# Gate logits as a first output times the gate plus gate columns behind the value projection, in a kernel of two attention layers and a mixture of experts

## The chip, the cores and the metric

The kernel runs on the 8 cores of one Trainium2 chip, two of 16 images on each core; nothing is exchanged between cores. The metric is the device time in microseconds of the slowest core. PE is TensorE, DVE is VectorE, ACT is ScalarE, POOL is GpSimd, SP is SyncE.

## The reference, cut to what matters

For each image of 1024 tokens with 64 channels:

```python
x = x + nin(attention(q, k, v of group_norm(x)), wo, bo)     # first layer, full softmax over 1024 tokens
t1 = tokens(x)
t2 = t1 + causal_attention(layernorm(t1), Wq, Wk, Wv)        # second layer
u = layernorm(t2)
probs = softmax(u @ gate_w.T + gate_b, over tokens)          # 32 experts
topv, topi = top_k(probs over tokens, 8)                     # 8 tokens for each expert
pooled = sum over k of u[topi] * topv
out = t2 + scatter_add(topi, expert_mlp(pooled) * topv)
```

All is float32. The gate matrix is centred over channels in the kernel, so that the logits of a token are `(t2 @ gate) * rstd` with the layer norm's `rstd`: the mean drops out. Before the gate values are used, the logits are turned so that an expert of an image is a partition and the 1024 tokens lie along it; two top-8 searches over 512 tokens each come first.

## The kernel before

Six phases of attention follow each other: layer 1 of image 0 and of image 1, then layer 2 of image 0 for its even and its odd token tiles (halves a = 0 and 1), then the same for image 1. A phase works in units: PE makes a bank of scores (`score`, two matmuls, L877 and L879, in layer 2 with a mask, L875), ACT the exponential (L1136) into one of four buffers, and PE multiplies two units at a time with the values (`values`, L898). Two score banks alternate. DVE and POOL add the exponentials up (`add_rows`, L563); DVE also takes row maxima of the next phases' scores (`piece`, PE L852, DVE L1489 and L1492), three banks in a ring. At the end of a phase ACT copies the values out (L1145), PE sums the rows (`f1.rs`, `f2.rs`, L761), DVE takes their transpose and reciprocal (L1385, L1391), PE projects by the value matrix (`f1.out`, `f2.out`, L783, into the one bank `proj_ps`), DVE multiplies with the reciprocal (L1399) and adds the layer's input (L1405). This gives t1 (layer 1) and t2 (layer 2). Then come the statistic of the layer norm (`l2.stat`: L1411, L1415, L1418 on DVE and a power on POOL, L1219) and the norm itself.

The gate before: `gc` (L786 and L1428) makes the centred gate. When t2 of a half is there, PE transposes it (`moe.pairs` for the whole of image 0, `moe.tr` for a half of image 1), ACT copies the result to `ut`, PE multiplies with the gate (`moe.both`, `moe.lg`), and DVE multiplies with rstd into `by_token` (L1441, L1448). `moe.tn` transposes the logits (L828), DVE searches the top 8 of each half (L1455). What follows, from there to the end, is the choice of tokens, the experts' matmuls and the output.

The order is written out by hand. Every engine walks through the same numbered slots (`for slot in range(SLOTS)`), 16 slots a unit, and in each slot issues what the tables put there: `VALUE_SLOTS`, `PIECE_SLOTS`, `ADD_SLOTS` (with `VECTOR_ADDS`, the additions that DVE does), `COPY_SLOTS`, and `SIDES` for all named steps, which `LATER` shifts for single engines. An engine works strictly in this order, and waits on semaphores. The steps that share the bank `fin_ps` wait for each other in the order of `SIDES` through one counter, `fin_step`. Names end in the half (`f2.out1`), and the second part of a key is the image.

## Time and profile before

| | |
|---|---|
| median of 3 runs | 150.33 us (148.96 to 150.9) |
| the profiled execution | 150.33 us |
| its spans, 8 cores | 145.4 to 148.5 us, slowest core 3 |
| busy in the span, core 3 | PE 134.3, DVE 99.3, ACT 65.5, POOL 57.2 us |
| granted clock, mean of a core | 0.928 to 0.988 |
| chain that ended last, by engine | PE 60%, DVE 13%, issue 9%, POOL 6%, ACT 5%, DMA 4% |

A span runs from the first to the last instruction of a core. Busy time of PE contains modelled ends of matmuls, so PE's starts say more than its share. A granted clock of 1.00 is 2.4 GHz, one of 0.50 is 1.2 GHz.

### The profile page before, as it was taken

The numbers are of one execution on the slowest core, as the hardware profiler recorded it, in microseconds if no ns is written. First come the engines' busy times: TensorE is split into PE (matmuls) and PEld (weight loads), VectorE is DVE, ScalarE is ACT, GpSimd is POOL, SyncE is SP. The second block draws the span as 40 slices with busy tenths as digits, with TensorE's granted clock in tenths as the row PEclk, the third lists the DMA queues.
The fourth block names the chain that finished last, engine by engine and source line by source line (L and its number), as shares of the span: only waits on it lengthen the run. The fifth ranks groups of instructions, "written<-read, shape, count | busy, mean of one in ns | idle before, by whom it ended". The sixth has DMA issues, their size and how long they took to land.

```text
span 148.5 us, 2758 instructions; the slowest of 8 cores (145.4 to 148.5 us)
## 1 busy us (share of the span) xinstructions
PE 134.3 (90%) x976; PEld 84.2 (57%) x976; DVE 99.3 (67%) x302; ACT 65.5 (44%) x130; POOL 57.2 (39%) x61
## 2 busy tenths in 40 slices
PE   7589799789999998999999989999999998988991
PEld 7466567454545254344446344674466666978690
DVE  0575896999998526994768983679955375494021
ACT  1726515634543244359634558336446241154211
POOL 6053740033543930446791062092352328910000
PEclk9955956999999999999999999999999996599998
DMA  4869992000000000000000000000000000000005
GB/s 150 171 214 331 322 304 117 0 0 0 0 4 0 0 0 2 0 0 0 4 0 0 2 0 4 0 2 0 4 0 0 0 7 0 0 0 0 4 4 144
DMA packets 3344, 6.66 MB, mean 45 GB/s; under 512 B 762, under 2 KB 2554, under 8 KB 3074
## 3 DMA queue, kind: packets, MB, share of 16 engines
q1 hardware_dynamic: 2178, 5.77, 12.1%
q10 hardware_dynamic: 1152, 0.71, 2.1%
q8 instruction: 8, 0.13, 0.4%
q14 instruction: 6, 0.05, 0.1%
HBM read 5.95 MB, written 0.52 MB: 44 GB/s over the span
## 4 chain that ended last, share of the span: by engine, by line
PE 60%; DVE 13%; issue 9%; POOL 6%; ACT 5%; DMA 4%; ACTq 0%; POOLq 0%; DVEq 0%
PE values_out L898 11%; PE maxima_in L852 8%; PE scores L877 7%; DVE maxima L1492 5%; PE scores L879 5%; DMA masks_f<-in_shape_masks 4%; POOL prob_sum L590 3%; PE proj_ps L783 3%; ACT probs L1136 3%; POOL ln_rstd L1219 2%; PE fin_ps L761 2%; DVE prob_sum L590 2%; PE fin_ps L835 1%; PE proj_ps L1024 1%; PE scores L1007 1%
## 5 line engine op out<-in xcount | busy, mean ns | idle before, releaser
L1136 ACT ACTIVATE probs<-scores 128x512 f32<-128x512 f32 (+3 forms) x62 | 31.3, 517 | 31.4 <-PE scores L879 28.3
L1492 DVE TENSOR_REDUCE maxima<-maxima_in 128x1 f32<-128x512 f32 (+3 forms) x46 | 27.3, 614 | 5.7 <-PE maxima_in L852 5.5
L590 POOL TENSOR_TENSOR prob_sum<-prob_sum,probs 128x1024 f32<-128x1024 f32 (+2 forms) x11 | 22.2, 2020 | 17.0 <-DVE prob_sum L590 8.8
L877 PE MATMUL scores<-queries_lo,keys_hi 72*128 72x512 f32 (+3 forms) x62 | 26.1, 422 | 1.2 <-DVE queries_lo L1479 0.6
L852 PE MATMUL maxima_in<-keys,queries 128*128 128x512 f32 (+3 forms) x62 | 23.0, 412 | 2.1 <-DVE maxima L1492 1.9
L879 PE MATMUL scores<-queries,keys 128*128 128x512 f32 (+3 forms) x62 | 22.5, 363 | 0.0
L877 PEld LDWEIGHTS scores<-queries_lo,keys_hi 72*128 72x128 f32 x62 | 12.0, 193 | 12.9 <-ACT probs L1136 9.1
L852 PEld LDWEIGHTS maxima_in<-keys,queries 128*128 128x128 f32 x62 | 11.6, 199 | 12.2 <-issue 9.3
L1219 POOL TENSOR_TENSOR ln_rstd<-ln_var,minus_half 128x4 f32<-128x4 f32 (+1 forms) x6 | 8.5, 1422 | 24.7 <-DVE ln_var L1418 17.8
L898 PE MATMUL values_out<-probs,x_sb 128*64 128x512 f32 x64 | 17.0, 616 | 0.3 <-ACT probs L1136 0.2
L879 PEld LDWEIGHTS scores<-queries,keys 128*128 128x128 f32 x62 | 12.0, 193 | 0.7
L898 PE MATMUL values_out<-probs,normed 128*64 128x512 f32 (+3 forms) x60 | 12.0, 453 | 0.4 <-ACT probs L1136 0.2
L905 PE MATMUL values_out<-warm 128*128 128x128 bf16 x102 | 8.7, 261 | 1.0 <-DVE warm L1494 1.0
L905 PEld LDWEIGHTS values_out<-warm 128*128 128x128 bf16 x102 | 8.1, 122 | 1.1 <-DVE warm L1494 1.0
L1489 DVE CUSTOM_DVE_ANT_0 masked<-maxima_in,mask_q 128x128 f32<-128x128 f32 (+3 forms) x16 | 7.7, 483 | 1.6 <-PE maxima_in L852 1.6
L1145 ACT COPY out_raw<-values_out 128x512 f32<-128x512 f32 x6 | 3.5, 587 | 8.9 <-PE values_out L898 8.9
L1236 POOL TENSOR_TENSOR x_bias<-x_sb,bias_full 128x512 f32<-128x512 f32 x2 | 2.6, 1276 | 11.8 <-DVE bias_full L1363 11.8
L1479 DVE TENSOR_TENSOR queries_lo<-fin_ps,block_rows_sb 8x512 fp32r<-8x512 f32 x6 | 4.1, 689 | 4.1 <-PE fin_ps L835 4.0
L898 PEld LDWEIGHTS values_out<-probs,x_sb 128*64 128x64 f32 x64 | 3.3, 135 | 5.7 <-issue 3.2
L614 POOL TENSOR_SCALAR u_all<-t_all,ln_mv,ln_rstd 128x64 f32<-128x64 f32 x9 | 5.1, 580 | 1.2 <-DVE ln_shift L1423 1.0
L590 DVE TENSOR_TENSOR prob_sum<-prob_sum,probs 128x1024 f32<-128x1024 f32 (+1 forms) x5 | 5.3, 1057 | 0.3 <-ACT probs L1136 0.2
L898 PEld LDWEIGHTS values_out<-probs,normed 128*64 128x64 f32 x60 | 3.2, 134 | 3.3 <-issue 1.7
(220 smaller groups left out, 217.0 us busy)
## 6 DMA issues: line engine op xcount, KB each, us to landing
...
channel_consts<-in_by_channel ACTq DMA_DIRECT2D x1, 176.5 KB, 6.5
...
```

The lines of the kernel that those rows point to most:

```text
L590: ins = ops.tensor_tensor(view(total[:, :]), view(base[:, :]), view(new), ALU.add)
L614: ins = ops.tensor_scalar(dst[:, t, :], src[:, t, :], ln_mv[:, t, 0:1], ln_rstd[:, t:t + 1], ALU.subtract, ALU.mult)
L783: mm = pe.matmul(proj_ps[:, j * width:(j + 1) * width], out_raw[:, j * P:(j + 1) * P], weights, start=True, stop=True)
L852: pe.matmul(maxima_in[:, p % NM, 0:w * P], queries[s][n][:, c * P:(c + 1) * P], keys[s][n][:, h * HALF:h * HALF + w * P], start=True, stop ...
L877: pe.matmul(bank, keys_hi[s][n][:, key_cols(t)], queries_lo[s][n][:, columns], start=not masked, stop=False, skip_group_check=masked)
L879: pe.matmul(bank, keys[s][n][:, key_cols(t)], queries[s][n][:, columns], start=False, stop=True, skip_group_check=masked).then_inc(scores_ ...
L898: mm = pe.matmul(values_out[part * C:(part + 1) * C, j0 * P:HALF], v_sb[:, t, :], probs[:, i % NP, lo:hi], start=i == 0, stop=i == last[pa ...
L905: pe.matmul(values_out[:, 0:P], warm[:, :], warm[:, :], start=True, stop=True)
L1136: nc.scalar.activation(probs[:, i % NP, lo:hi], scores[:, (PHASE_START[d] // GRAIN + u) % NST, 0:hi - lo], ACT.Exp, scale=SCALE).then_inc( ...
L1219: T.tensor_tensor(of_half(ln_rstd[:, :], a), of_half(ln_var[:, :], a), of_half(minus_half[:, :], a), ALU.pow).then_inc(norm_step, 1)
L1489: V.tensor_tensor_reduce(masked[:, p % NM, 0:w * P], maxima_in[:, p % NM, 0:w * P], mask_q[:, HALF - w * P:], 1.0, NEG_HUGE, ALU.add, ALU. ...
L1492: V.reduce_max(maxima[s][:, c, h:h + 1], maxima_in[:, p % NM, 0:w * P], AX.X).then_inc(maxima_taken, 1)
```

## The change

The product with the gate is split: `t2 @ gate = t1 @ gate + recip * (values @ Wv.T @ gate)`. For this

- `gv`, a new step behind `gc`, multiplies the value matrix with the gate on PE and puts the result behind the value matrix (`wv_gate`, 64 + 32 columns); the constants get another copy of the value matrix, 64 columns.
- `f2.out` now has 96 columns a tile: `proj_ps` holds the projected values and the gate columns.
- `t1.tr` and `t1.lg`, new steps in the middle of the attention, transpose t1 of an image on PE, copy it to `ut` on ACT, multiply with the gate on PE and copy the result to `t1_gate` on ACT.
- `moe.gt`, four small DVE instructions a half, reads the gate columns from `proj_ps`, multiplies with the reciprocal of the row sums and adds `t1_gate`. `f2.out` of the next half waits for it (`gate_taken`), since it writes the same bank.
- `moe.pairs`, `moe.both`, `moe.tr` and the matmuls of `moe.lg` are removed. The multiplication with rstd stays on DVE in four halves; that of image 1's first half is done by ACT in four instructions.
- All tables of the order are new. Beside what the diff shows: two pieces of maxima move behind the first scores of the next phase for layer 2, the row product `r1b` of image 1 moves from DVE to ACT, `p1.low0` and `p1.low1` move behind some pieces of the first phase, and DVE's norms of t1 take the tile that POOL had.

```diff
@@ tables @@
 SIDES = {
...
-    ("f1.rs", 0): 274, ("f1.out", 0): 274, ("gc", 0): 330, ("l1.stat", 0): 340, ("l1.norm", 0): 369,
...
-    ("f2.out0", 1): 929, ("moe.pairs", 0): 930, ("moe.both", 0): 945, ("l2.stat0", 1): 975, ("moe.tr0", 1): 979,
-    ("f2.rs1", 1): 983, ("f2.out1", 1): 986, ("moe.lg0", 1): 995, ("moe.tr1", 1): 998, ("l2.stat1", 1): 1000,
-    ("moe.lg1", 1): 1001, ("l2.norm0", 1): 1002, ("moe.tn0", 1): 1003, ("moe.tn1", 1): 1005, ("l2.norm1", 1): 1015,
...
+    0): 286, ("f1.out", 0): 286, ("gc", 0): 322, ("gv", 0): 325, ("l1.stat", 0): 338, ("t1.tr", 0): 341, ("t1.lg",
...
+    0): 603, ("r2b", 0): 610, ("l1.norm", 1): 614, ("p2.tr", 1): 645, ("p2.qa", 1): 673, ("p2.qb", 1): 676, ("f2.rs0",
+    0): 707, ("m2a", 1): 726, ("moe.gt0", 0): 735, ("r2a", 1): 740, ("f2.out0", 0): 740, ("l2.stat0", 0): 759,
+    ("f2.rs1", 0): 785, ("m2b", 1): 822, ("moe.lg0", 0): 831, ("r2b", 1): 834, ("f2.out1", 0): 834, ("l2.norm0",
+    0): 835, ("l2.stat1", 0): 879, ("moe.gt1", 0): 885, ("moe.lg1", 0): 891, ("l2.norm1", 0): 892, ("f2.rs0", 1): 918,
+    ("f2.out0", 1): 918, ("l2.stat0", 1): 974, ("f2.rs1", 1): 975, ("moe.gt0", 1): 983, ("f2.out1", 1): 987,
+    ("moe.lg0", 1): 989, ("l2.stat1", 1): 997, ("moe.gt1", 1): 1000, ("moe.tn0", 1): 1003, ("moe.lg1", 1): 1008,
+    ("moe.tn1", 1): 1010, ("l2.norm0", 1): 1013, ("l2.norm1", 1): 1021,
 }
 LATER = {
...
-        ("moe.lg0", 1): 6, ("moe.lg1", 1): 4, ("moe.tn0", 1): 5, ("moe.tn1", 1): 5,
+        ("f2.out0", 1): 35, ("f2.out1", 1): 5, ("moe.tn0", 1): 4, ("moe.tn1", 1): 7,
...
 VALUE_SLOTS = [
-    [113, 146, 178, 210, 241, 243, 245, 246],
-    [337, 353, 369, 385, 418, 450, 482, 500],
-    [545, 577, 609, 611],
-    [657, 706, 738, 740],
-    [801, 817, 849, 850],
-    [929, 945, 961, 980],
+    [113, 113, 193, 193, 210, 242, 244, 246],
+    [337, 370, 370, 401, 430, 450, 482, 500],
+    [564, 593, 612, 612],
+    [665, 706, 739, 739],
+    [849, 850, 850, 853],
+    [964, 964, 977, 977],
 ]
 ADD_SLOTS = [
-    [0, 96, 125, 160, 185, 209, 241, 249],
-    [0, 362, 378, 417, 428, 453, 484, 498],
-    [0, 609, 0, 0],
-    [0, 715, 737, 743],
-    [0, 820, 850, 870],
-    [0, 932, 962, 974],
+    [0, 72, 103, 140, 185, 195, 215, 217],
+    [0, 378, 398, 418, 427, 467, 481, 498],
+    [0, 611, 0, 0],
+    [0, 713, 735, 762],
+    [0, 848, 855, 912],
+    [0, 928, 965, 971],
 ]
-VECTOR_ADDS = [[1, 3, 5], [1, 2, 3], [1], [], [1], [1, 3]]
+VECTOR_ADDS = [[1, 5, 6], [1, 2, 3], [1], [2], [1, 3], [2, 3]]
...
-COPY_SLOTS = [241, 497, 609, 737, 849, 977]
+COPY_SLOTS = [247, 497, 609, 767, 853, 982]
+BIAS_SLOTS = [110, 0]
+HIDDEN_SLOT = 1007
...
-FILL = {53: 14}
+FILL = {53: 19}
...
-    "gc": ["mm", "gc"],
+    "gc": ["mm", "gc"], "gv": ["mm", "gv"], "t1.tr": ["tr", "ut"], "t1.lg": ["mm", "g"],
+SCALED_BY_ACT = ("moe.lg0", B - 1)
...
-                  "wv_t": C, "wo": C, "a_wq": C, "a_wk": C, "a_wv_t": C, "gate_t": E, "bv": 1}
+                  "wv_t": C, "wo": C, "a_wq": C, "a_wk": C, "a_wv_t": C, "gate_t": E, "a_wv": C, "bv": 1}
...
     def result_tiles(a):
-        width = NT * C if a is None else NJ * C
-        return proj_ps[:, 0:width].rearrange("p (t c) -> p t c", c=C)
+        if a is None:
+            return proj_ps[:, 0:NT * C].rearrange("p (t c) -> p t c", c=C)
+        return proj_ps[:, 0:NJ * (C + E)].rearrange("p (t c) -> p t c", c=C + E)[:, :, 0:C]
+
+    def result_gates():
+        return proj_ps[:, 0:NJ * (C + E)].rearrange("p (t c) -> p t c", c=C + E)[:, :, C:]
...
@@ PE @@
                     pe.wait_ge(proj_step, done("proj_step", "p2.qb", B - 1, "lo"))
+                    pe.wait_ge(fin_step, done("fin_step", "gv", 0, "gv"))
+                    if (n, a) != (0, 0):
+                        pe.wait_ge(gate_taken, set_of(n, a) - 1)
                     if PHASES[d - 1][0] == 2:
                         pe.wait_ge(fin_step, done("fin_step", f"f2.out{PHASES[d - 1][2]}", PHASES[d - 1][1], "sc"))
 
-                weights, width = (w_scaled[n][:, :], P) if s == 1 else (const("a_wv_t"), C)
+                weights, width = (w_scaled[n][:, :], P) if s == 1 else (wv_gate[:, :], C + E)
                 for j in range(NJ):
                     mm = pe.matmul(proj_ps[:, j * width:(j + 1) * width], out_raw[:, j * P:(j + 1) * P], weights,
                                    start=True, stop=True)
...
-            elif name == "moe.pairs":
+            elif name == "gv":
+
+                step("mm")
+                for part in (first, second):
+                    mm = pe.matmul(fin_ps[part, 0:E], const("a_wv", first), gate_pair[first, 0, :], start=True, stop=True)
+                mm.then_inc(fin_step, 1)
+            elif name == "t1.tr":
+
+                step("tr")
+                pe.wait_ge(fin_step, done("fin_step", "f1.out", n, "t"))
+                transposes(fin_ps, t1[n]).then_inc(fin_step, 1)
+            elif name == "t1.lg":
+
+                step("mm")
+                for j in range(NJ):
+                    mm = pe.matmul(fin_ps[:, j * 2 * E:(j + 1) * 2 * E], ut[:, j * P:(j + 1) * P],
+                                   gate_pair[:, :, :].rearrange("c a e -> c (a e)"), start=True, stop=True)
+                mm.then_inc(fin_step, 1)
...
-            elif stem == "moe.tr":
...
-                for j in range(NJ):
-                    mm = pe.transpose(maxima_in[0:C, a, j * P:(j + 1) * P], t2[n][:, 2 * j + a, :], ident_f)
-                mm.then_inc(raw_turned, 1)
-            elif stem == "moe.lg":
-
-                pe.wait_ge(raw_copied, set_of(n, a))
-                if a:
-                    pe.wait_ge(exp_done, done("exp_done", len(PHASES) - 1, len(UNITS[-1]) - 1))
-                else:
-                    pe.wait_ge(logits_scaled, set_of(n, a) - 1)
-                part = (first, second)[a]
-                for j in range(NJ):
-                    mm = pe.matmul(logits_of(n, a)[:, j * E:(j + 1) * E], ut[part, j * P:(j + 1) * P],
-                                   gate_pair[part, a, :], start=True, stop=True)
-                mm.then_inc(logits_made, 1)
...
@@ ACT @@
-            elif name == "moe.pairs":
-                act.wait_ge(raw_turned, set_of(n, None))
-                nc.scalar.copy(ut[:, :], maxima_in[:, 0, :]).then_inc(raw_copied, 1)
-            elif stem == "moe.tr":
-                act.wait_ge(raw_turned, set_of(n, a))
-                act.wait_ge(logits_made, set_of(n - 1, a))
-                nc.scalar.copy(ut[(first, second)[a], :], maxima_in[0:C, a, :]).then_inc(raw_copied, 1)
+            elif name == "t1.tr":
+                act.wait_ge(fin_step, done("fin_step", name, n, "tr"))
+                nc.scalar.copy(ut[:, :], fin_ps[:, :]).then_inc(fin_step, 1)
+            elif (name, n) == SCALED_BY_ACT:
+                act.wait_ge(norm_step, done("norm_step", f"l2.stat{a}", n, "rs"))
+                act.wait_ge(gate_taken, set_of(n, a))
+                act.wait_ge(logits_scaled, set_of(n, a) - 1)
+                for q in tiles_of(a):
+                    ins = nc.scalar.activation(image_columns(by_token[:, q, :], n),
+                                               raw_logits[:, q, :].rearrange("p (r x) -> p r x", r=R), ACT.Copy,
+                                               scale=ln_rstd[:, q:q + 1])
+                ins.then_inc(logits_scaled, 1)
+            elif name == "t1.lg":
+                act.wait_ge(fin_step, done("fin_step", name, n, "mm"))
+                nc.scalar.copy(t1_gate[n][:, :, :].rearrange("p t e -> p (t e)"), fin_ps[:, 0:NT * E]).then_inc(fin_step, 1)
...
@@ DVE @@
-            elif name == "moe.both":
-                dve.wait_ge(norm_step, done("norm_step", "l2.stat1", n, "rs"))
-                dve.wait_ge(logits_made, set_of(n, None))
-                V.tensor_tensor(by_token[:, :, :].rearrange("p t (r x) -> p t r x", r=R)[:, :, :, n * QUADS:(n + 1) * QUADS],
-                                logits_of(n, None).rearrange("p (t r q) -> p t r q", t=NT, r=R),
-                                ln_rstd[:, :].unsqueeze(2).unsqueeze(3).to_broadcast([P, NT, R, QUADS]),
-                                ALU.mult).then_inc(logits_scaled, 1)
-            elif stem == "moe.lg":
+            elif name == "gv":
+                V.tensor_copy(wv_gate[:, 0:C], const("a_wv_t"))
+                step("gv")
+                V.tensor_copy(wv_gate[:, C:], fin_ps[:, 0:E]).then_inc(fin_step, 1)
+            elif stem == "moe.gt":
+                dve.wait_ge(out_ready, 1 + phase_index(2, n, a))
+                if n:
+                    dve.wait_ge(logits_scaled, set_of(n - 1, a))
+                dve.wait_ge(fin_step, done("fin_step", "t1.lg", n, "g"))
+                for j in range(NJ):
+                    q = 2 * j + a
+                    ins = V.scalar_tensor_tensor(out=raw_logits[:, q, :], in0=result_gates()[:, j, :], scalar=recip[:, q:q + 1],
+                                                 in1=t1_gate[n][:, q, :], op0=ALU.mult, op1=ALU.add)
+                ins.then_inc(gate_taken, 1)
+            elif stem == "moe.lg" and (name, n) != SCALED_BY_ACT:
                 dve.wait_ge(norm_step, done("norm_step", f"l2.stat{a}", n, "rs"))
-                dve.wait_ge(logits_made, set_of(n, a))
+                dve.wait_ge(gate_taken, set_of(n, a))
+                if (n, a) == (1, 1):
+                    dve.wait_ge(logits_scaled, set_of(n, a) - 1)
                 V.tensor_tensor(by_token[:, a:NT - 1 + a:2, :].rearrange("p j (r x) -> p j r x", r=R)[:, :, :, n * QUADS:(n + 1) * QUADS],
-                                logits_of(n, a).rearrange("p (j r q) -> p j r q", j=NJ, r=R),
+                                raw_logits[:, a:NT - 1 + a:2, :].rearrange("p j (r q) -> p j r q", r=R),
                                 of_half(ln_rstd[:, :], a).unsqueeze(2).unsqueeze(3).to_broadcast([P, NJ, R, QUADS]),
                                 ALU.mult).then_inc(logits_scaled, 1)
```

## Rows read from the trace of the kernel before

**Rows 1.** Span and mean granted clock of three cores

```profile
core 0: 147.9 us, clock 0.942
core 1: 145.4 us, clock 0.977
core 3: 148.5 us, clock 0.928
```

**Rows 2.** Core 3 by stretches: busy (instructions) of PE, PEld, DVE, ACT, POOL; PEclk; DMA; GB/s

```profile
24.00:36.00 12.00, 10.04 (x49) 6.46 (x48) 10.40 (x21) 5.52 (x10) 2.55 (x2) 0.97 0.03 13
...
46.00:72.00 26.00, 25.22 (x117) 10.80 (x116) 16.55 (x46) 12.83 (x23) 12.01 (x6) 1.00 0.00 0
81.00:88.00 7.00, 6.21 (x35) 2.82 (x33) 6.26 (x29) 3.44 (x8) 1.76 (x1) 1.00 0.00 1
95.00:102.20 7.20, 6.84 (x79) 4.73 (x77) 5.90 (x25) 2.93 (x9) 4.55 (x5) 1.00 0.00 1
```

**Rows 3.** PE in order of time, core 3, layer 1 of image 1: start, us, what

```profile
58.58 0.41 PE L790 MATMUL fin_ps<-channel_consts,ones_f 64*128 64x32 f32 x2 [0.17 <-DVE t L1405]
58.91 0.50 PE L877 MATMUL scores<-queries_lo,keys_hi 72*128 72x512 f32 x1
...
61.26 1.08 PE L898 MATMUL values_out<-probs,x_sb 128*64 128x512 f32 x4
...
62.94 1.08 PE L898 MATMUL values_out<-probs,x_sb 128*64 128x512 f32 x4
```

**Rows 4.** Core 0, from the last exponential to the searches, engine by engine

```profile
122.84 0.97 PEld L783 LDWEIGHTS proj_ps<-channel_consts,out_raw 128*128 128x128 f32 x8 [0.38 <-ACT out_raw L1145]
...
121.31 0.43 DVE L590 TENSOR_TENSOR prob_sum<-prob_sum,probs 128x256 f32<-128x256 f32 x1 [0.22 <-ACT probs L1136]
...
123.15 0.18 DVE L1391 RECIPROCAL recip<-row_sum 128x4 f32<-128x4 f32 x1
...
127.42 0.29 DVE L1448 TENSOR_TENSOR by_token<-scores,ln_rstd 128x128 f32<-128x128 f32 x1 [1.09 <-PE scores L821]
127.93 1.29 DVE L1455 MAX8 top_halves<-maxima_in 128x8 f32<-128x512 f32 x2 [0.23 <-PE maxima_in L828]
...
121.00 0.28 ACT L1136 ACTIVATE probs<-scores 128x128 f32<-128x128 f32 x1 [0.61 <-PE scores L879]
...
126.20 1.01 POOL L1219 TENSOR_TENSOR ln_rstd<-ln_var,minus_half 128x4 f32<-128x4 f32 x1 [0.48 <-DVE ln_var L1418]
```

**Rows 5.** Core 3, the last projection and the second search

```profile
121.59 1.10 PE L783 MATMUL proj_ps<-channel_consts,out_raw 128*128 128x64 f32 x8
...
129.20 0.70 DVE L1455 MAX8 top_halves<-maxima_in 128x8 f32<-128x512 f32 x1 [0.15 <-PE maxima_in L828]
```

**Rows 6.** Core 3 by stretches, behind the last projection

```profile
125.00:127.00 2.00, 1.65 (x8) 1.65 (x8) 0.08 (x1) 0.30 (x1) 1.90 (x3) 0.50 0.00 0
```

**Rows 7.** DVE in order of time, core 3, the centring of the gate

```profile
59.02 0.41 DVE L1433 SCALAR_TENSOR_TENSOR gate_pair<-fin_ps,channel_consts 64x32 f32<-64x32 f32 x2 [0.50 <-PE fin_ps L790]
```

**Rows 8.** PE in order of time, core 3, the last phase

```profile
115.69 0.66 PE L678 MATMUL maxima_in<-masks_f,t_all 128*128 128x128 f32 x4
116.18 0.22 PE L875 MATMUL scores<-mask_k,ident_b 128*128 128x128 bf16 x1
...
117.41 1.10 PE L801 MATMUL maxima_in<-gate_pair,ut 128*128 128x64 f32 x8
118.33 0.31 PE L877 MATMUL scores<-queries_lo,keys_hi 72*128 72x128 f32 x1
...
119.94 0.60 PE L810 MATMUL maxima_in<-masks_f,t_all 128*64 128x128 f32 x4 [0.22 <-issue]
120.47 0.44 PE L898 MATMUL values_out<-probs,normed 128*64 128x128 f32 x4
```

**Rows 9.** PE in order of time, core 3, the first layer's output projection

```profile
54.55 1.05 PE L783 MATMUL proj_ps<-w_scaled,out_raw 128*128 128x128 f32 x8
```

**Rows 10.** DMA issues: what, queue, KB each, us to landing

```profile
channel_consts<-in_by_channel ACTq DMA_DIRECT2D x1, 176.5 KB, 6.5
```

71 lines of the change are left out of this document (34 added, 37 removed), and 30 rows, old and new, of tables (LATER, PIECE_SLOTS, SIDES).

## The prediction

> **What bounds the kernel now.** I read the span of every core first, then the busy time by stretches, then the chain of work that ended last, and then PE, DVE, ACT and POOL in order of time around the edits. The slowest core needs 148.5 us and the quickest 145.4 [rows 1]. That execution took 150.33 us, which is also the median of the three runs, so 1.83 us lie around the span, and I add them at the end.
>
> From 46 to 72 us PE is busy for 25.22 of 26 us [rows 2]. Its matmul ends are modelled, so I look at starts: from one value group to the next are 1.68 us, and they hold one score pair and one value group with nothing waiting between [rows 3]. What PE gets to do in addition there should move the end. From 81 to 88 us 0.79 us of PE are idle, from 24 to 36 us 1.96 us [rows 2].
>
> Behind the last exponential a chain begins that alternates between the engines. I call its end E, the start of the last value projection T0, and the end of the second top-8 search M. Core 0 has E at 121.28, T0 at 122.84 and M at 129.22 [rows 4]. From M to the end of its span there are 18.7 us, on core 3 there are 18.6 (M at 129.90) [rows 1, 5]; the change edits no work there. T0 to M takes 6.38 us on core 0 and 8.31 on core 3. Core 3 had the lower clock there (0.50, so 1.2 GHz) after a full clock [rows 6].
>
> **What the removed branch is worth.** In this chain the transposes of t2, their copy and the gate matmul of the last half go away. On core 0 the statistic's power on POOL ends at 127.21, and the product that needs both starts at 127.42, released by the gate matmul [rows 4]. So the two branches end 0.2 us apart: where the clock is full, the removal alone gives 0.2 us. Only on a core like core 3 is the removed branch the longer one.
>
> **What PE gets in addition.** Image 0: gv waits for the two gc instructions of DVE, which end at 59.43, while PE was free at 58.91 [rows 3, 7]: 0.52 us, since the order puts gv ahead of the next scores. Its matmuls: gc's two take 0.33 us [rows 3], gv has four, so 0.33 to 0.66, and I take 0.4. Four transposes of t1 cost 0.49 (115.69 to 116.18), the gate matmuls 0.92 (117.41 to 118.33) [rows 8]. Together 2.33 us. The 0.78 us that are idle from 46 to 72 can hide none or all of that amount; I take 0.4 and get +1.93. ACT's copies, one of them ahead of an exponential, lie beside, as ACT works only 12.83 of these 26 us [rows 2]. Image 1: 1.41 us, less the 0.79 idle from 81 to 88: +0.62.
>
> The wider value projection I cost at nothing: eight instructions with 128 columns took 1.05 us, with 64 columns 1.10 [rows 5, 9], so the weights set the pace. Did the columns set it, 96 of them would cost half of 1.10 more, and 128 would have cost twice.
>
> **What PE loses ahead of E.** The three removed steps cost 0.49, 0.92 and 0.53 (119.94 to 120.47) [rows 8]: -1.94 us.
>
> **DVE.** One reading of gate columns is four small instructions. The nearest row is gc's 0.20 each [rows 7], a lower bound is a quarter of the 0.43 us that one 128x256 instruction takes [rows 4], an upper one that time for each; I take 0.2, so 0.8 us a half. The one of image 0's first half, and an addition of 0.43 that moves from POOL to DVE, now stand among the masked maxima, a stretch in which DVE has 1.30 us idle [rows 2]. Between 0 and 1.2 us can show; I take 0.3. The moves of value groups behind the last scores of a phase, two maxima pieces behind the next scores, a row product from DVE to ACT and the first additions I take at zero, with 0.4 us either way: PE has the same number of matmuls there. The 32 KB more of constants ride on a load of 176.5 KB that lands in 6.5 us [rows 10], long before use; by size they cost 1.2 us if that cover were gone.
>
> E therefore moves by 1.93 + 0.62 + 0.3 - 1.94 = +0.9 us.
>
> **The new wait.** The last projection writes the bank that the image's first half still holds, so it now waits for the second-to-last reading of gate columns. In DVE's new order that reading stands behind the last addition, the whole statistic of the first half, and the transpose and reciprocal of the sums. On core 0 those run from 121.31 to 123.33, so to E + 2.05 [rows 4]. The reading makes it E + 2.85, and PE starts at about E + 2.96. Before it started at E + 1.56, released by ACT's copy [rows 4]. That is +1.4 us (+1.0 to +2.3 by the bounds above). Queued behind this wait on PE are the projection, both transposes of logits and the last token sums; the scaling, the statistic and the next reading on DVE wait for that projection.
>
> **From T0 to M after.** The power starts at T0 + 3.36 [rows 4]; beside it DVE reads the last gate columns to T0 + 4.1. Then comes the first search, 0.70 us [rows 5], which the order puts ahead of the product: 4.8. The product takes 0.29 [rows 4]: 5.1. Transposes, 0.49 as above with 0.1 of handover, and the second search of 0.70: 6.4 to 6.5. A core with full clock gets 0.1 us slower than before. Core 3 loses its slow gate matmuls, which gives back 1.4 (8.31 to about 6.9, transposes still at 1.2 GHz).
>
> **The sum.** Core 0: 147.9 + 0.9 + 1.4 + 0.1 = 150.3. Core 3: 148.5 + 0.9 + 1.4 - 1.4 = 149.4. The slowest decides: 150.3 + 1.83 = 152.1 us, 1.2% above the 150.33 of before. With all low ends of the single terms at once (all idle time used, the moves at -0.4, the wait at +1.0) it is 150.5; with all high ends (no idle time used, 0.66 for gv, 1.2 on DVE, +0.4, a wait of +2.3) it is 155.0. The high ends hardly come together, so the forecast's own range is 150.5 to 153.8.
>
> **Rivals.**
> First, on the other side: PE's busy time is no full load, and the added transposes and gate matmuls run in gaps that the trace doesn't separate. For it: weight loads fill only 10.80 of the 26 us [rows 2]. Against it: the even 1.68 us. Then the 2.55 us don't show: core 0 gets 147.75, the time is 149.6. From 1.8 us hidden on, the kernel isn't slower. The Trainium skill, page "Perfetto Trace Analysis", section "Identifying the Most-Contended Engine", speaks for this rival: a high matmul share is a poor sign of how near TensorE is to its limit, and the share of the weight loads a better one. By that rule the sum would be 149.6 and not 152.1; I hold with the starts.
>
> Second: the order laid anew fills the beginning. PE's 1.96 idle us from 24 to 36 [rows 2] come from DVE's row of reductions and projections; the new order mixes them differently. For it: the idle time is there. Against it: DVE has the same list to do before the row of maxima is there, and is busy 10.40 of the 12 us. All of it gone: 150.1.
>
> Third: two of these together, or one with the clock. Core 1 has 2.5 us less than core 0 [rows 1]. The first two together give 147.6; with a better clock on the slowest cores, 145 to 147.3.
>
> Fourth: the thinned tail costs clock. Between the last sums and the last transposes PE would have 1.1 us of projection and one set of transposes in over 6 us. Core 3's clock was at 1.2 GHz behind its own last projection [rows 6]. If the lower clock now reaches past M, the transposes of gates and the token matmuls run at it. Core 3's T0 to M, 8.31 against 6.38, bounds what such a stretch costs: up to 1.9 us; with 0.8 to 1.9 the time is 152.9 to 154.0. Also for it speaks the Trainium skill, page "TensorE: Matmul & The Clock Gate", section "Part 1: The HAM clock gate": the throttled clock is the resting state, and only activity lifts it; by that, 154.0 rather than 152.1.
>
> **Chances.** Forecast (150.5 to 153.8) 0.36, first rival alone 0.14, second alone 0.07, third 0.18, fourth 0.25. The likeliest gives 152.1. About 2%, so 147.3 and 153.3 us, is what a measurement of this kernel can tell from no change. Below 147.3 lies the third case, 0.18; above 153.3 lie 0.16 of the fourth and 0.08 of the forecast, 0.24; between them 0.58. The range 147.0 to 154.4 leaves out some 0.15 below and 0.05 above.
>
> **What would show it.** Right: PE idle for about 1.8 us ahead of the last projection, released by a small DVE instruction with the row sums' reciprocal as a factor; about half a us idle behind gc; E about 0.9 us later; M - T0 near 6.5 us on every core. Wrong: the last projection still released by ACT's copy, or E earlier than before, which would mean that the added PE work is hidden or the order gained elsewhere. A clock of 0.5 behind M would be the fourth rival.

## The result, and the profile after

| | before | changed |
|---|---|---|
| median of five runs | 150.33 us (148.96 to 151.39) | 157.71 us (155.73 to 159.35) |
| the profiled execution | 150.33 us | 156.08 us |
| its slowest core, median of its cores | 148.5, 147.8 us | 154.2, 151.4 us |

The ratio is 1.039 (95% interval 1.031 to 1.046): slower, where 152.1 us and a range of 147.0 to 154.4 had been forecast. Medians stand over all runs; the ratios leave out runs in which one die was disturbed.

Three of the cores after (span and mean granted clock; against [rows 1]):

```profile
core 0: 154.2 us, clock 0.923
core 1: 152.6 us, clock 0.922
core 4: 150.0 us, clock 0.966
```

Two things have to be told apart: what every core loses, and what only the slowest loses. For the first I cut the attention at the start of each phase's first exponential. These are the rows of ACT on core 4 of the changed kernel (start, us, what; the first number is the cut):

```profile
22.71 1.19 ACT L1143 ACTIVATE probs<-scores 128x512 f32<-128x512 f32 x2
...
80.95 0.60 ACT L1143 ACTIVATE probs<-scores 128x512 f32<-128x512 f32 x1 [1.66 <-PE scores L878]
...
90.70 1.06 ACT L1143 ACTIVATE probs<-scores 128x512 f32<-128x512 f32 x2
...
105.00 0.60 ACT L1143 ACTIVATE probs<-scores 128x512 f32<-128x512 f32 x1 [0.92 <-PE scores L878]
...
114.09 1.12 ACT L1143 ACTIVATE probs<-scores 128x512 f32<-128x512 f32 x2 [0.17 <-PE scores L878]
...
121.31 0.28 ACT L1143 ACTIVATE probs<-scores 128x128 f32<-128x128 f32 x1 [1.68 <-PE scores L878]
```

E is 121.31 + 0.28 = 121.59. In the kernel before, the five starts of phases lie on its core 4 at 23.90, 79.98, 88.03, 101.84 and 110.01, and E at 118.88. Cut in this way, the stretches of one kernel agree on cores with full clock, mostly within 0.2 us, so they can be compared across kernels one by one. Medians over those cores, in us ("both layer 1" is the two phases of the first layer; the later columns are experiments 2 to 4 below; * marks that no core had full clock there, so the median of all):

| stretch | before | changed | new gates, old order | old gates, new order | no t1 terms |
|---|---|---|---|---|---|
| both layer 1 | 56.10 | 58.36 | 58.18 | 56.67 | 57.16 |
| layer 2, image 0, first half | 8.05 | 9.75 | 10.25 | 8.56 | 8.56 |
| layer 2, image 0, second half | 13.80 | 14.31 | 13.81 | 14.31 | 14.33 |
| layer 2, image 1, first half | 8.17 | 9.08 | 8.20 | 8.14 | 9.07 |
| layer 2, image 1, second half, to E | 8.87 | 7.50 | 7.52 | 8.38 | 7.49 |
| E to T0 | 1.56 | 2.94 | 2.94 | 1.55 | 2.91 |
| T0 to M | 6.39 | 7.17* | 6.96* | 6.39 | 6.69* |
| M to the end | 18.67 | 18.85* | 19.08* | 18.66 | 20.32* |

The first five rows sum to 94.99 before and 99.00 after: up to E the changed kernel is 4.0 us longer, not 0.9. A part doesn't reach the end in this pair of executions, as the first exponentials start 1.7 us earlier (median over the cores 24.7 before, 23.0 after). That is no gain of the order: in the kernels run here the first exponential ends between 22.3 and 27.1 us in the old order and between 22.3 and 26.8 in the new one. It goes with the gates instead. The median start over the cores is 24.2 to 24.7 us in the three kernels with the old gates (the kernel before, experiments 3 and 10) and 22.6 to 23.5 in the thirteen with the new ones, in either order. Already PE's first matmul that waits for the load of the masks starts at a median of 6.6 to 6.9 us in the former and of 5.6 to 6.3 in the latter; why that load lands earlier wasn't tried.

Within a kernel the cores lie up to 4.3 us apart, and the latest go with the clock: in the sixteen kernels, ten cores had a granted clock of 0.50 for 17 us ahead of their first exponential, and it starts on them at 25.66 to 26.52 us; on no other core is it later than 25.41.

The tail on core 0, beside [rows 4] (all engines, in order of time):

```profile
124.83 0.28 ACT L1143 ACTIVATE probs<-scores 128x128 f32<-128x128 f32 x1 [1.69 <-PE scores L878]
...
126.60 0.31 DVE L1392 STREAM_TRANSPOSE row_sum<-fin_ps 128x128 f32<-128x128 f32 x1
...
126.94 0.18 DVE L1398 RECIPROCAL recip<-row_sum 128x4 f32<-128x4 f32 x1
127.06 0.73 DVE L1456 SCALAR_TENSOR_TENSOR raw_logits<-proj_ps,recip,t_gate 128x32 f32<-128x32 f32 x4
...
128.04 1.56 PE L796 MATMUL proj_ps<-wv_gate,out_raw 128*128 128x96 f32 x8 [1.73 <-DVE raw_logits L1456]
129.39 1.06 PE L827 MATMUL maxima_in<-masks_f,by_token 128*128 128x128 f32 x4
...
132.36 0.69 DVE L1471 MAX8 top_halves<-maxima_in 128x8 f32<-128x512 f32 x1
132.97 0.27 DVE L1464 TENSOR_TENSOR by_token<-raw_logits,ln_rstd 128x128 f32<-128x128 f32 x1
...
133.39 1.09 PE L827 MATMUL maxima_in<-masks_f,by_token 128*128 128x128 f32 x4 [2.93 <-DVE by_token L1464]
...
134.51 0.70 DVE L1471 MAX8 top_halves<-maxima_in 128x8 f32<-128x512 f32 x1 [1.27 <-PE maxima_in L827]
```

The last projection waits 1.73 us for the reading of gate columns, T0 - E is 128.04 - 125.11 = 2.93 us, and M is 135.21. The projection and the two transposes run slowly (1.56, 1.06 and 1.09 us; with full clock, in experiment 6, 1.10, 0.62 and 0.63). All eight cores fall to a granted clock of 0.50 here; before, three kept it until after M.

And the middle of the attention on core 0, the step gv (PE and DVE in order of time), with two lines by stretches under it (length, then busy time of PE, PEld, DVE, ACT and POOL; clock; DMA):

```profile
56.18 0.41 DVE L1440 SCALAR_TENSOR_TENSOR gate_pair<-fin_ps,channel_consts 64x32 f32<-64x32 f32 x2 [0.50 <-PE fin_ps L803]
...
56.64 0.30 PE L808 MATMUL fin_ps<-gate_pair,channel_consts 64*64 64x32 f32 x4 [0.50 <-DVE gate_pair L1440]
56.88 0.80 PE L876 MATMUL scores<-queries_lo,keys_hi 72*128 72x512 f32 x1
...
57.00:67.00 10.00, 10.00 (x28) 4.90 (x30) 7.33 (x29) 3.19 (x6) 2.67 (x1) 0.50 0.01 2
...
129.00:138.00 9.00, 6.07 (x43) 5.63 (x43) 6.59 (x24) 2.41 (x4) 6.20 (x10) 0.50 0.00 1
```

PE waits half a us for DVE between gc and gv, and from the next scores on the clock of this core is 0.50 for ten us. It takes 62.76 us for both phases of layer 1, 4.4 us more than a core with full clock. That makes core 0 the slowest, although it starts first of all; the next slowest, core 1, has 152.6 us.

### The profile page after: what moved, and what is told of

It reads as the page before. It is cut to its first block and busy times, and to the rows that moved or that the text cites. A ratio compares the mean times of both kernels' runs of the same rounds, so it can differ in the third digit from the quotient of the medians.

```text
span 154.2 us, 2780 instructions; the slowest of 8 cores (150.0 to 154.2 us)
## 1 busy us (share of the span) xinstructions
PE 134.7 (87%) x973; PEld 84.1 (55%) x973; DVE 103.9 (67%) x321; ACT 66.2 (43%) x139; POOL 55.5 (36%) x59
## 2 busy tenths in 40 slices
DMA packets 3344, 6.69 MB, mean 43 GB/s; under 512 B 762, under 2 KB 2554, under 8 KB 3074
## 5 line engine op out<-in xcount | busy, mean ns | idle before, releaser
L1143 ACT ACTIVATE probs<-scores 128x512 f32<-128x512 f32 (+3 forms) x62 | 30.5, 516 | 31.0 <-PE scores L878 26.6
L1508 DVE TENSOR_REDUCE maxima<-maxima_in 128x1 f32<-128x512 f32 (+3 forms) x46 | 27.1, 615 | 4.3 <-PE maxima_in L851 4.0
L600 POOL TENSOR_TENSOR prob_sum<-prob_sum,probs 128x1024 f32<-128x1024 f32 (+1 forms) x9 | 19.7, 2186 | 22.5 <-ACT probs L1143 14.2
L851 PE MATMUL maxima_in<-keys,queries 128*128 128x512 f32 (+3 forms) x62 | 22.4, 408 | 2.4 <-DVE maxima L1508 1.4
L897 PE MATMUL values_out<-probs,x_sb 128*64 128x512 f32 x64 | 18.7, 683 | 0.1
L897 PE MATMUL values_out<-probs,normed 128*64 128x512 f32 (+3 forms) x60 | 10.8, 445 | 0.8 <-ACT probs L1143 0.8
L904 PE MATMUL values_out<-warm 128*128 128x128 bf16 x102 | 9.8, 279 | 1.0 <-DVE warm L1510 1.0
L904 PEld LDWEIGHTS values_out<-warm 128*128 128x128 bf16 x102 | 9.2, 132 | 1.1 <-DVE warm L1510 1.0
L600 DVE TENSOR_TENSOR prob_sum<-prob_sum,probs 128x1024 f32<-128x1024 f32 (+2 forms) x7 | 6.7, 954 | 2.6 <-POOL prob_sum L600 1.9
L796 PE MATMUL proj_ps<-wv_gate,out_raw 128*128 128x96 f32 x32 | 4.8, 297 | 2.0 <-DVE raw_logits L1456 2.0
L1373 DVE TENSOR_TENSOR keys<-proj_ps,keys 64x512 fp32r<-64x512 f32 x2 | 1.4, 684 | 7.2 <-ACT keys L1079 7.2
```

Of the source, the lines that this page charges most:

```text
L600: ins = ops.tensor_tensor(view(total[:, :]), view(base[:, :]), view(new), ALU.add)
L796: mm = pe.matmul(proj_ps[:, j * width:(j + 1) * width], out_raw[:, j * P:(j + 1) * P], weights, start=True, stop=True)
L851: pe.matmul(maxima_in[:, p % NM, 0:w * P], queries[s][n][:, c * P:(c + 1) * P], keys[s][n][:, h * HALF:h * HALF + w * P], start=True, stop ...
L897: mm = pe.matmul(values_out[part * C:(part + 1) * C, j0 * P:HALF], v_sb[:, t, :], probs[:, i % NP, lo:hi], start=i == 0, stop=i == last[pa ...
L904: pe.matmul(values_out[:, 0:P], warm[:, :], warm[:, :], start=True, stop=True)
L1143: nc.scalar.activation(probs[:, i % NP, lo:hi], scores[:, (PHASE_START[d] // GRAIN + u) % NST, 0:hi - lo], ACT.Exp, scale=SCALE).then_inc( ...
```

## Experiments

The working theory after these rows: the wait ahead of the last projection is as forecast; added PE work, and the order itself, cost more than forecast; and the new gaps cost clock. The rivals stand in the expectations.

**1. The reading of image 1's first half moved ahead** (DVE only):

```diff
 LATER["dve"]
+        ("moe.gt0", 1): -29,
```

> The changed kernel with one step moved: DVE reads the gate columns of image 1's first half right behind the scaling and bias addition of that half, ahead of the last two row-sum additions and of the statistic; nothing else is edited. Theory A (the last projection waits for the bank that this reading frees): the idle 1.73 us of PE ahead of the last projection go, the projection is released by ACT's copy again, T0 - E falls from 2.93 to about 1.5 us, and the end comes 1.4 us earlier, with up to 0.5 us more because a shorter tail also loses less clock: about 155.5 to 156.3 against the 157.7 of the changed kernel, ratio to the kernel before 1.03. Theory B (the tail is paced by DVE's own list, which has the same four instructions either way): T0 moves but M and the end stay, 157 to 158. Theory C (the four readings ahead of the additions delay E): E later by 0.7 us, half of the gain lost.

Measured: 154.47 us, 1.034 of before (1.020 to 1.048). T0 - E is 1.67 us. The projection follows the row sums with no wait (PE on core 0, in order of time, with E at 122.19):

```profile
123.28 0.64 PE L771 MATMUL fin_ps<-prob_sum,ones_f 128*32 128x128 f32 x16 [0.60 <-issue]
123.86 1.13 PE L796 MATMUL proj_ps<-wv_gate,out_raw 128*128 128x96 f32 x8
```

All stretches up to E stay within 0.03 us of the changed kernel. So the wait is that of the bank, it costs 1.27 us, and the four readings delay nothing where they stand now: theory A by the stretches; B and C fall. The time came out below all three numbers, and its interval overlaps that of the changed kernel, so it adds nothing to this.

**2. The new gates in the old order.** All tables of the kernel before, and for the new steps:

```diff
 SIDES (tables of the kernel before)
+    ("gv", 0): 333, ("t1.tr", 0): 341, ("t1.lg", 0): 361, ("t1.tr", 1): 557, ("t1.lg", 1): 558,
+    ("moe.gt0", 0): 795, ("moe.lg0", 0): 861, ("moe.gt1", 0): 862, ("moe.lg1", 0): 912, ("moe.gt0", 1): 990,
+    ("moe.lg0", 1): 995, ("moe.gt1", 1): 1001, ("moe.lg1", 1): 1005,
```

> The changed kernel's computation (wider projection, gate columns, t1 branch) issued in the order of the kernel before: all tables of slots and engine choices of before, the new steps at slots next to those of the changed kernel, the reading of image 1's first half still behind the statistic and the reciprocal (so the new wait stays). Theory A (the new order costs nothing net; the added work and the wait cost all): E and the end as in the changed kernel, 156 to 158. Theory B (the order itself costs, 0.5 us in the second phase of image 0 and 0.9 us in the first phase of image 1, where a row of maxima and the normalizations got behind additions on DVE): E about 1.4 us earlier than in the changed kernel, on a core with full clock at about 120.2 instead of 121.6, and 1.4 us less in time, 155 to 156.5. T0 - E stays near 2.9 by both.

Measured: 154.74 us, 1.027 (1.010 to 1.043). The sum up to E is 97.96 us, 1.0 less than in the changed kernel. The 0.5 and 0.9 us of theory B are both gone (13.81 and 8.20); image 0's first half of layer 2 got 0.5 longer instead. That is theory B by the stretches, with 1.0 us where 1.4 had been expected.

**3. The old gates in the new order.** The kernel before with all tables of the changed one; `moe.pairs`, `moe.both`, `moe.tr` and `moe.lg` keep their slots.

> The kernel before, with its own gate branch, issued in the changed kernel's order (all its tables; the steps that only the kernel before has keep their slots). Theory A (the order is neutral, 0 +- 0.4 us): within 0.5 us of the kernel before, 150 to 151. Theory B (the order costs 1.4 us in the phases behind image 1's transposes): E 1.0 to 1.5 us later than in the kernel before, 151.3 to 152. A gain of 1 us at the beginning, which the changed kernel shows on its first exponential (23.3 against 24.4 on cores with full clock) would have to be gone by the second phase (53.6 against 53.8) in both.

Measured: 152.85 us, 1.017 (1.005 to 1.029). The sum up to E is 96.06, so the order alone costs 1.1 us, as theory B has it: 0.57 in layer 1, 0.5 in each half of image 0's layer 2, nothing in the next, and it gains 0.49 in the last. For the second half of image 0 the trace of the changed kernel shows where (DVE on core 4):

```profile
95.18 0.68 DVE L1385 TENSOR_TENSOR queries_lo<-proj_ps,queries 64x512 fp32r<-64x512 f32 x1 [1.45 <-ACT queries L1088]
96.44 0.29 DVE L1505 CUSTOM_DVE_ANT_0 masked<-maxima_in,mask_q 128x128 f32<-128x128 f32 x1 [0.57 <-PE maxima_in L851]
96.65 0.08 DVE L1505 DVE_READ_ACCUMULATOR2_ANT maxima<- 128x1 f32 x1
96.65 0.68 DVE L1385 TENSOR_TENSOR queries_lo<-fin_ps,queries 64x512 fp32r<-64x512 f32 x1
```

A masked maximum that waits for PE now stands between the two low parts of the queries, and the row sums, which need the bank of the second, come 2.36 us after the first low part (97.54) instead of 1.71. A piece moved by one place holds up a bank two steps on.

**4. Without the t1 branch.** Left out: for both images the transposes of t1, the gate matmuls and both copies; the readings add a constant, so the logits lack that term.

```diff
-    ("t1.tr", 0), ("t1.lg", 0), ("t1.tr", 1), ("t1.lg", 1) in SIDES and LATER
-                                                 in1=t1_gate[n][:, q, :], ...
+                                                 in1=const("gate_t")[:, 0:E], ...
```

> The changed kernel without the t1 branch: for both images the four transposes of t1, ACT's copy, the gate matmuls of t1 and ACT's second copy are left out, and the readings add a constant in their place, so the logits lack the term t1 times gate. gc, gv, the wider projection, the readings and the order stay. Theory A (what the trace of the changed kernel shows: on full clock the second phase of image 0's attention got 1.3 us longer, of which 0.5 us belong to gv, and the first phase of image 1's chain 1.7 us longer): E earlier by 0.8 + 1.7 = 2.5 us, 155.2. Theory B (the sums of the prediction, with idle time absorbing part): 1.0 + 0.6 = 1.6 us earlier, 156.1. Theory C (PE's added work is hidden): no change, 157.7. The wait ahead of the last projection stays at 1.7 us in each.

Measured: 1.20 us less in layer 1 and 1.19 in image 0's first half of layer 2, 2.39 together, all other stretches to T0 equal. The sum is near theory A's 2.5, though not its split of 0.8 and 1.7; theory C falls, as PE's added work isn't hidden. The time, 159.75 us, can't be read for this: 1.5 us came up behind M in the profiled execution of 153.77, and the executions spread up to 160.76. PE stands still within 13 equal idle matmuls (PE on core 3):

```profile
142.71 0.40 PE L902 MATMUL values_out<-warm 128*128 128x128 bf16 x4
144.16 0.68 PE L902 MATMUL values_out<-warm 128*128 128x128 bf16 x9 [1.05 <-issue]
```

**5. gv and the product of image 0's first half later:**

```diff
 SIDES / LATER
-    ("t1.tr", 0): 341, ("t1.lg", 0): 361,   pe ("gv", 0): 10
+    ("t1.tr", 0): 353, ("t1.lg", 0): 369,   pe ("gv", 0): 14,   dve ("gv", 0): 15, ("moe.lg0", 0): 38
```

> The changed kernel with two steps moved in its order. First, gv's four matmuls stand behind the next scores and value group instead of directly behind gc, DVE's two copies for gv behind the statistic, and the t1 transposes and gate matmuls of image 0 one score group later. Second, DVE's product of image 0's first-half logits stands behind the maxima row and the scaling of the other half instead of ahead of two additions and that row. Theory A: the first takes away the half us that PE waits between gc and gv (the second phase from 28.02 to about 27.5 us), the second gives the 0.9 us of the first phase of image 1 back (9.09 to about 8.2 us); E 1.4 us earlier behind the first exponential, 98.4 to 97.0, and the time from 157.7 to about 156; with gv's gap gone no core shows a granted clock of 0.5 between 56 and 67 us. Theory B (those waits are slack that something else fills): the two phases stay within 0.2 us, 157 to 158.

Measured: 154.03 us, 1.026 (1.017 to 1.036). The stretches don't bear theory A out: layer 1 went from 58.36 to 58.28, not by half a us, and the 0.66 us won in image 1's first half (9.08 to 8.42) were given back by half in the next (7.50 to 7.84). Together 0.4 us. But no core falls to 0.50 behind gc, while all still do around T0. The interval of the time still overlaps that of the changed kernel.

**6. The tail filled:**

```diff
-FILL = {53: 19}
+FILL = {53: 19, 986: 20, 1004: 45}
```

> The changed kernel with idle matmuls of the warm kind in the tail, 20 between the last row sums and the last projection (in the 1.7 us that PE waits there) and 45 between the two transposes of logits; nothing else. Theory A (the thinned tail costs clock): no core falls to a clock of 0.5 there, the last projection goes from 1.56 back to about 1.1 us, T0 to M from 7.2 to 6.5 and M to the end from 18.85 to 18.65: 0.9 us earlier, about 156.8. Theory B (the clock falls there for another reason, or the fills only delay the transposes): T0 to M stays at 7 or grows, no gain. T0 - E stays at 2.95 by both.

Measured: 156.72 us, 1.038 (1.028 to 1.048). All eight cores keep the full clock from E to M; T0 to M is 6.25 us on every one, M to the end 18.62 where the clock stays full (PE on core 0):

```profile
126.38 1.10 PE L796 MATMUL proj_ps<-wv_gate,out_raw 128*128 128x96 f32 x8 [0.47 <-DVE raw_logits L1456]
127.32 0.62 PE L827 MATMUL maxima_in<-masks_f,by_token 128*128 128x128 f32 x4
127.77 2.68 PE L913 MATMUL values_out<-warm 128*128 128x128 bf16 x45
131.27 0.63 PE L827 MATMUL maxima_in<-masks_f,by_token 128*128 128x128 f32 x4 [0.82 <-DVE by_token L1464]
```

The mechanism of theory A is there with 1.1 us; the time didn't fall. In this execution four cores had the other drop, from 58 to 60 us on; one of them, core 2, took 62.52 us for layer 1 and is the slowest.

**7 and 8. Old order, both repairs, then with fills.** Experiment 2 with the reading at 957 instead of 990, gv behind the next score and value group, t1 of image 0 at 354 and 370; then

```diff
-FILL = {53: 14}
+FILL = {53: 14, 990: 18, 1004: 22}
```

> The changed kernel's computation in the order of the kernel before (as in the second experiment), with the reading of image 1's first half right behind its scaling and addition and with gv, DVE's copies for it and the t1 steps of image 0 behind the next score and value group. Theory A (added PE work, the reading's place and the order are separate terms that add): from the first exponential to E 96.9 us (97.4 of the second experiment less 0.5), T0 - E 1.6, T0 to M 6.7, so about 2.0 us less than the second experiment, 152.5 to 153; still slower than the kernel before, since the t1 branch and gv on PE cost 2.9 us there and the removed branch gives back 1.35. Theory B (without the order's loss and the wait the branch removed at the end wins): 149 to 150.

> The kernel of the run before this one, with 18 idle matmuls between the last projection and the first transpose of logits and 22 between the two transposes. Theory A: the tail keeps its clock, T0 to M 6.4 and M to the end 18.65, 0.4 us less than without the fills: 152.2. Theory B (the fills delay the transposes, or the clock falls anyway): 152.5 to 153.5.

Measured: 151.28 us, 1.005 (1.000 to 1.010), and 150.84, 1.002 (0.997 to 1.006). Layer 1 57.65 (0.53 less than in experiment 2), T0 - E 1.52, T0 to M 6.74 without and 6.29 with fills. No core drops in the middle in either. The stretches add up as theory A has them; the time of the first came out 1.2 us under its number, between the two theories, which fits with the middle drops that left with the gap. Of the 3.9% of the changed kernel none that can be measured is left. Up to E the filled kernel is still 2.4 us longer than the kernel before (97.44 against 94.99). On the median core two things make up for that: a start that is 1.8 us earlier, as in all kernels with the new gates, and 1.0 us from T0 to M. The fills by themselves bring nothing measurable in time, 1.005 to 1.002. Three of the filled kernel's cores:

```profile
core 1: 146.6 us, clock 1.000
core 2: 149.6 us, clock 0.939
core 7: 145.8 us, clock 0.988
```

**9. The gap behind gc filled** in the changed kernel (the fills there wait for the first phase's copy instead of the last one's):

```diff
-FILL = {53: 19}
+FILL = {53: 19, 330: 8}
```

> The changed kernel with 8 idle matmuls of the warm kind in the half us between gc and gv; the order is the changed kernel's. What it tells apart: cores of the changed kernel and of four of its variants show a granted clock of 0.50 from about 57 us on, for 3.4 or 10.2 us, in 1 to 4 of the 8 cores of each profiled execution; in the three variants whose gv stands behind the next scores and values, none of 24. Theory A (the idle half us behind gc brings the clock down there): with the gap filled no core falls between 56 and 70 us; the second phase on full clock stays at 28.0 us, since the fills run in idle time; the slowest core loses up to 2.5 us, the time is 155 to 156. Theory B (the drop comes with gc, gv and the t1 steps themselves, wherever PE waits): it stays, 157 to 158.

Measured: no core drops behind gc; clock 1.00 from 56 to 70 us on all eight, layer 1 58.37 us. With experiment 13 that is none of 16 cores with the gap filled, where the five kernels with the open gap (the changed one and experiments 1, 2, 4 and 6) show 12 of 40: the idle half us brings the clock down. On ten of the twelve the drop is short and costs 1.0 to 1.5 us of layer 1, on two it lasts ten us and costs 4.4. The time stayed: 156.29 us, 1.044 (1.033 to 1.056). The tail still drops on all cores, and core 0, the slowest here, has a new drop in the last phase, from 117.6 us on, that costs 1.6 us.

**10. The kernel before, its tail filled:**

```diff
-FILL = {53: 14}
+FILL = {53: 14, 996: 4, 999: 10}
```

> The kernel before with idle matmuls in its tail: 4 between the gate matmuls of image 1's first half and the transposes of its second, 10 in the 0.67 us that PE waits for ACT's copy of these transposes. Theory A (the cores of the kernel before that fall to a clock of 0.50 behind the last projection, five of eight in its profiled execution, lose it for want of work there): all cores have T0 to M 6.4 us, the cores that had 147.8 to 148.5 come to 146.5, and the time falls from 150.3 to about 149. Theory B (PE is without work for only 0.67 us of that stretch, so fills can't help): T0 to M stays near 7.9 on some cores, 150 to 150.5.

Measured: 149.32 us, 0.998 (0.993 to 1.003). T0 to M is 6.54 us on all cores, where four had 7.88 to 8.31; the median core goes from 147.8 to 146.7. The slowest is one whose first exponential ended at 27.1 us. So theory A holds for the tail, though the time doesn't change by anything that can be measured.

**11 and 12. Image 1's t1 steps behind exponentials and scores,** on the kernel of experiment 8 (12 with the shifts in `LATER` to match):

```diff
 experiment 11, LATER["act"]
+        ("t1.lg", 1): 20,
 experiment 12
-    ("t1.tr", 1): 557, ("t1.lg", 1): 558,        [545, 577, 609, 611],
+    ("t1.tr", 1): 562, ("t1.lg", 1): 577,        [561, 578, 609, 611],
```

> The kernel of the eighth experiment (the new gates in the old order, both repairs, tail filled) with one step of ACT moved: its copy of image 1's gate matmuls of t1 stands behind the exponentials of the next two score groups instead of ahead of the first of them. Theory A (the first phase of image 1's chain is long, 10.24 us against 8.03 before, because the exponential stands on ACT behind a copy that waits for PE's gate matmuls, and PE's scores wait for that exponential): 10.24 falls to about 9.4 us, 0.8 us in time. Theory B (PE's 1.4 us of added work and the wait for t1 make all of the 2.2 us): no change.

> As the run before this one, but the t1 steps of image 1 are laid behind scores altogether: the first value group and the transposes of t1 behind the fourth score group instead of ahead of it, the gate matmuls behind the fifth, ACT's two copies behind the exponentials of these. Theory A (PE's added work of 1.4 us is all that must remain): the phase takes 8.03 + 1.4 = 9.4 us or less, about 1 us earlier in time than the eighth experiment, 149.8 to 150: at or just below the kernel before. Theory B (PE has real idle time to hide it in, as the sum of the prediction took it): 8.7 us, 149.2. Theory C (scores and exponentials only trade places): 10 us or more.

Measured: 150.53 us, 1.006 (1.002 to 1.011), and 150.87, 0.9995 (0.994 to 1.005). The stretch goes from 10.25 to 9.78 us in both, between the theories each time. So the copy ahead of the exponential cost 0.47 us, and 1.73 us remain over the 8.05 of before in both ways of laying the PE work; what they are beyond the 1.4 us of added PE work stays open.

**13 and 14. Both gaps closed** in the changed kernel: the fills of 6 and 9 together; and gv and image 0's t1 steps moved as in 5 (the product not) with the fills of 6.

> The changed kernel with both fills: 8 idle matmuls between gc and gv, and in the tail the 20 and 45 of the sixth experiment; the order is the changed kernel's. Filling the tail alone took 0.9 us from T0 to M and 0.2 behind M on every core, and filling the gap behind gc alone took the mid-attention drops away, yet neither moved the time (156.7 and 156.3 against 157.7). Theory A (the two drops are alternatives: whichever is left sets the slowest of eight cores): with both filled no core has a clock of 0.5 between 40 us and M, the slowest span falls from 154.2 to about 151.5 and the time to 153 to 153.7, some 2 to 2.5% above the kernel before. Theory B (the time is set by the clock of the first 27 us, which moves the first exponential between 22.3 and 27.1 us in every kernel here, and by the added work): 155.5 to 156.5.

> The changed kernel with gv and image 0's t1 steps behind the next scores and values, as in the fifth experiment (the product of image 0's first half stays where the changed kernel has it), and with the tail filled by 20 and 45 idle matmuls. Theory A (gaps that cost clock, no matter how they are closed): no drop between 40 us and M, 153 to 153.5 us. Theory B (the fifth experiment's 154.0 came from the moved product): 155 or more. The reading of image 1's first half stays behind the statistic, so T0 - E stays at 2.95 in both runs.

Measured: 154.44 us, 1.027 (1.022 to 1.033), and 155.48, 1.026 (1.020 to 1.032), against 1.039 (1.031 to 1.046). No core of the first drops behind gc or between T0 and M; its median core has 150.1 us instead of 151.4 (span and clock):

```profile
core 1: 149.0 us, clock 0.996
core 3: 152.6 us, clock 0.941
core 5: 148.7 us, clock 0.989
```

Closing both took some 1.2%, with intervals that just touch, where either fill alone took nothing that could be measured. That both have to be closed isn't shown: experiment 5, with the first gap closed by the move and the tail open, came to 1.026 too, of which the moved product accounts for some 0.2%, and in the old order the tail's fills took nothing measurable (7 and 8).

The slowest core of the first is now the one whose first exponential ends the latest, 26.3 us. And a third place appears: in the last phase, ahead of E, cores 0 and 2 drop from 115.6 us on and lose 1.6 us each, and in the profiled execution of the second, 158.08 us, cores 2 and 6 drop for ten us there and lose 4.05 each; experiments 1 and 9 show it on one core each. What brings it on wasn't tried. So theory A holds for the two places that were closed, but not its "no drop between 40 us and M", and its times were not reached. The median of the second lies in theory B's range, while its ratio equals that of experiment 5.

## Why the prediction was wrong, by its own steps

**The new wait: right.** "PE starts at about E + 2.96", released by the reading of gate columns: 2.94 on all cores, and experiment 1 takes it away again.

**Image 0's share on PE, +1.93: near in size, in part by luck.** In the old order the new gates cost 2.08 us in layer 1 (58.18 less 56.10), in the new order 1.69 (58.36 less 56.67): 1.20 for t1 and the other 0.49 for gv, where 1.01 and 0.92 had been set. The two misses offset each other. Moving gv took back 0.53 in the old order and 0.08 in the new, so its cost depends on the order.

**Image 1's share, "1.41 us, less the 0.79 idle from 81 to 88: +0.62": the step that failed first.** It cost 1.19 us in the new order and 2.20 in the old. The idle time was subtracted as if PE could use it, but it stands behind exponentials that the new steps push along. PE and ACT on core 4 of the changed kernel show it, beside [rows 2]:

```profile
82.62 0.42 PEld L688 LDWEIGHTS fin_ps<-masks_f,t 128*128 128x128 f32 x4 [0.46 <-DVE t L1412]
...
83.31 0.59 ACT L1101 COPY ut<-fin_ps 128x512 f32<-128x512 f32 x1 [0.40 <-PE fin_ps L688]
...
84.46 1.10 PE L819 MATMUL fin_ps<-gate_pair,ut 128*128 128x64 f32 x8
...
85.60 0.37 ACT L1113 COPY t_gate<-fin_ps 128x256 f32<-128x256 f32 x1 [1.70 <-PE fin_ps L819]
85.87 0.67 ACT L1143 ACTIVATE probs<-scores 128x256 f32<-128x256 f32 x2
...
86.31 0.33 PE L876 MATMUL scores<-queries_lo,keys_hi 72*128 72x128 f32 x1 [0.40 <-ACT probs L1143]
```

PE waits 0.46 us for t1; ACT waits 1.70 for the gate matmuls with an exponential behind it in its row, and PE's next scores wait for that exponential. "ACT's copies ... lie beside" was written of image 0, where they did; for image 1 it needed a look at what ACT has queued behind the copy. Experiment 11, in the old order, prices that part with 0.47. The same 0.79 is missing from the prediction's high end: with no idle time used its terms add up to 155.8 us and not 155.0.

**DVE, +0.3 (0 to 1.2): mis-sized, in its bounds but in another place.** The 0.91 us of image 1's first half appear only where the new gates and the new order meet (8.17, 8.20, 8.14, but 9.08). Core 4, DVE, ACT and PE:

```profile
109.30 0.29 DVE L1464 TENSOR_TENSOR by_token<-raw_logits,ln_rstd 128x128 f32<-128x128 f32 x1 [0.43 <-POOL ln_rstd L1226]
109.50 0.62 DVE L595 TENSOR_TENSOR prob_sum<-probs,ones_f 128x128 f32<-128x128 f32 x2
...
110.96 0.69 DVE L1495 TENSOR_TENSOR queries_lo<-fin_ps,block_rows_sb 8x512 fp32r<-8x512 f32 x1
111.68 0.17 DVE L1430 SCALAR_TENSOR_TENSOR ln_shift<-ln_mv,ln_rstd 128x4 f32<-128x4 f32 x1
...
111.88 0.77 ACT L1041 ACTIVATE u_all<-t_all,ln_shift,ln_rstd 128x64 f32<-128x64 f32 x2 [3.23 <-DVE ln_shift L1430]
...
112.56 0.25 ACT L1143 ACTIVATE probs<-scores 128x128 f32<-128x128 f32 x1
112.87 0.43 PE L897 MATMUL values_out<-probs,normed 128*64 128x128 f32 x2 [0.83 <-ACT probs L1143]
```

The product of logits waits for POOL's power at the head of DVE's row; additions, the row of maxima and the shift stand behind it; ACT's normalization waits 3.23 us for the shift, with the phase's last exponential queued behind, and PE 0.83 for that. Experiment 5, which moves the product alone there, gets 0.66 back, and the next phase takes 0.34 of it.

**The removed steps, -1.94: mis-sized.** They gave 1.35 us in the old order and 0.88 in the new. One of the three, 0.53 us, could not move E: on core 3 it runs from 119.94 us on [rows 8], behind the last scores, and the last exponential (ACT on core 3 of the kernel before) ends at 120.03:

```profile
119.75 0.28 ACT L1136 ACTIVATE probs<-scores 128x128 f32<-128x128 f32 x1 [0.61 <-PE scores L879]
```

The other two have 1.41 us, near the 1.35 of the old order. Why the new order gets less back wasn't tried.

**The moves, 0 with 0.4 either way: missed.** The order alone costs 1.07 (experiment 3). Together: 1.69 + 1.19 + 0.94 - 0.88 + 1.07 = 4.01, the growth up to E, where +0.9 had been forecast. By size the order and the removed steps are the largest misses, with 1.07 and 1.06 us, ahead of DVE with 0.64 and image 1 with 0.57.

**T0 to M of 6.4 to 6.5, and the fourth rival.** With full clock it is 6.25 (experiment 6), where the eight matmuls of 96 columns take 1.10 us, so that the wider projection costs nothing, as forecast; as built, 6.71 to 7.42, since all cores drop. So the rival that had 0.25 is the case that came, on top of the forecast's terms: 0.9 us to M and 0.2 behind it, in its bounds of 0.8 to 1.9. The Trainium skill, page "TensorE: Matmul & The Clock Gate", section "Part 1: The HAM clock gate", has the throttled clock as the resting state; the trace agrees in this tail, where idle matmuls alone lifted 0.50 to 1.00. What the forecast didn't have is a second place for the same rival: it saw the half us behind gc and priced it with 0.52, but where the clock goes with it, the same gap costs a core 1.0 to 1.5 us of layer 1, and 4.4 in two of twelve cases.

**The first rival** (PE's work hidden) falls with experiment 4: 2.39 us of it show. So does the Trainium skill's rule, page "Perfetto Trace Analysis", section "Identifying the Most-Contended Engine", as it was applied here: weight loads filled 10.80 of 26 us, and still PE's order had no room. **The second** (the new order fills the beginning) falls with the layer-1 stretch of experiment 3, 0.57 longer. The earlier first exponential of the new gates is a gain that no rival named.

**The sum for the time.** On the median core the parts are +4.0 to E, +1.4 for the wait, -0.1 for T0 to M (7.27 before, where five cores had the lower clock, 7.17 after), +0.2 behind M and -1.7 from the start: 3.8, with 3.6 measured. The start had no term in the forecast; by luck it hides part of the miss. The slowest core lies 0.7 above the median before and 2.8 after; 1.6 of this are the clock behind gc on core 0, as core 1 would otherwise decide with 152.6. In experiments 8, 10, 12 and 13 the slowest core is one that had the clock at 0.50 for 17 us ahead of its first exponential; what sets that clock wasn't tried.
